# A transformer block on eight cores: three down-projection groups with early normalisation, or two with in-place output

### What is the reference?

```python
def attn(x):                       # x: 32 x 2048 x 1024, 16 heads of 64
    Q, K, V = x @ Wq + bq, x @ Wk + bk, x @ Wv + bv
    # head h reads positions with index h % 4 inside groups of 4
    scores = einsum('bnshd,bnshd->bnsh', Qs, Ks) * 64 ** -0.5
    probs = softmax(scores, axis=2)
    return scatter(probs[..., None] * Vs) @ Wo + bo

def ffn(x):                        # weights int32, times 1/127; hidden 3072
    h = silu(x @ wg.T) * (x @ wu.T)
    return h @ wd.T

x = x + layernorm(attn(layernorm(x)))
x = x + layernorm(ffn(layernorm(x)))
```

### What does the change do?

Five things change together.

- The down projection goes through two groups of four tiles (`pd` fills all 8 PSUM banks) instead of groups of 3, 3 and 2.
- The transposed, normalised tiles 0 to 3 of the next unit are made at the start of that unit, no longer between the second and third down groups. The statistics of tiles 4 to 7 move there too.
- The second residual add goes to `x_tm` in place instead of a staging tile `ostg`. SyncE issues the out store, and GpSimd's load of the next x tile waits until that store has landed.
- The residual add behind attention (`resid2`) moves from GpSimd to VectorE, and it and its statistics are no longer put off until the next quarter.
- The PSUM tile for transposes is allocated for each stage instead of once.

```diff
-            b2groups = ((0, 1, 2), (3, 4, 5), (6, 7))
...
-                      for i in range(3)]
-                for grp, g_slices in enumerate(b2groups):
+                      for i in range(4)]
+                for grp in range(2):
                     for kcc in range(HCN):
...
                         P.wait("gpsimd", ac, M[("ln4apply", j)])
-                        if u * 8 + j >= 2:
-                            P.wait("gpsimd", dos[jsl], M.get(("ostore", u * 8 + j - 2), 0))
+                        P.wait("gpsimd", vc, M[("resid2", j)])
                         P.op("gpsimd", lambda g, j=j, jsl=jsl: g.tensor_tensor(
-                            ostg[:, D * jsl:D * jsl + D], t_sb[:, D * jsl:D * jsl + D],
+                            x_tm[:, D * j:D * j + D], t_sb[:, D * jsl:D * jsl + D],
                             x_tm[:, D * j:D * j + D], ALU.add), gc)
...
-                        P.wait("gpsimd", gc, M[("resid4", j)])
-                        P.op("gpsimd", lambda g, b=b_local, n=n, rr=rr, jsl=jsl: g.dma_start(
+                        P.wait("sync", gc, M[("resid4", j)])
+                        P.op("sync", lambda sy, b=b_local, n=n, rr=rr, j=j: sy.dma_start(
                             out=out_d[b, n * 512 + rr:(n + 1) * 512:4, :],
-                            in_=ostg[:, D * jsl:D * jsl + D]), dos[jsl], 16)
+                            in_=x_tm[:, D * j:D * j + D]), dos[jsl], 16)
                         M[("ostore", u * 8 + j)] = dos[jsl].n
                         if u + 1 < n_units:
-                            emit_xload(u + 1, j, M[("resid4", j)])
-                    if u + 1 < n_units:
-                        for j in g_slices:
-                            emit_ln1_stats(j)
-                        if grp == 1:
-                            M[("rst1a", u + 1)] = emit_batch_rstd(MV, 0, 4)
-                            for j in (0, 1, 2, 3):
-                                emit_xhat_tile(j, ptr2, M[("rst1a", u + 1)],
-                                               M[("b1_done", u)])
-                        elif grp == 2:
-                            M[("rst1b", u + 1)] = emit_batch_rstd(MV, 4, 8)
+                            emit_xload(u + 1, j, (dos[jsl], M[("ostore", u * 8 + j)]))
+                    if u + 1 < n_units and grp == 0:
+                        for ji in range(4):
+                            emit_ln1_stats(ji)
+                        M[("rst1a", u + 1)] = emit_batch_rstd(MV, 0, 4)
```

In the attention part:

```diff
+                for j in (0, 1):
+                    emit_xhat_tile(j, ptrU, M[("rst1a", u)], M.get(("b1_done", u - 1), 0), b2war)
                 emit_qk_mm(0)
                 load_wqk(2)
+                for j in (2, 3):
+                    emit_xhat_tile(j, ptrU, M[("rst1a", u)], M.get(("b1_done", u - 1), 0), b2war)
+                if u > 0:
+                    for j in (4, 5, 6, 7):
+                        emit_ln1_stats(j)
+                    M[("rst1b", u)] = emit_batch_rstd(MV, 4, 8)
-                pending = []
...
-                        P.wait("gpsimd", ac, M[("ln2apply", j)])
-                        P.op("gpsimd", lambda g, j=j, jsl=jsl: g.tensor_tensor(
+                    P.wait("vector", ac, M[("ln2apply", j)])
+                    P.op("vector", lambda v, j=j, jsl=jsl: v.tensor_tensor(
                         x_tm[:, D * j:D * j + D], x_tm[:, D * j:D * j + D],
...
-                    flush_pending()
...
                         M[("ln2apply", j)] = ac.n
-                        pending.append(mk_resid2(j))
+                        emit_resid2(j)
```

More of the change, by code:

```diff
@@ L130, in build_nc @@
         y_sb = E(nc.sbuf_tensor("y_sb", [128, 4 * D], BF16))
-        ostg = E(nc.sbuf_tensor("ostg", [128, 2 * D], F32))
         silu_sb = E(nc.sbuf_tensor("silu_sb", [128, 2 * 512], F32))
@@ L166, in build_nc @@
         gc = mk("g")
-        ptr2 = E(nc.psum_tensor("ptr2", [128, 2048], BF16))
         P = Rec()
@@ L172, in build_nc, with emit_xload @@
         P.op("vector", lambda v: v.memset(eps_c[:], EPS), vc)
-        def emit_xload(un, j, war_v):
+        def emit_xload(un, j, war=None):
             b_l, hf = un // 2, un % 2
@@ L177, in emit_xload @@
             rr = j // 2
-            if war_v:
-                P.wait("gpsimd", gc, war_v)
+            if war is not None:
+                P.wait("gpsimd", war[0], war[1])
             P.op("gpsimd", lambda g, b=b_l, n=n, rr=rr, j=j: g.dma_start(
@@ L245, in build_nc @@
         for j in range(8):
-            emit_xload(0, j, 0)
+            emit_xload(0, j)
             emit_ln1_stats(j)
@@ L283, in build_nc @@
             M[("scrq", rr)] = 32 * ((rr // 2) + 1)
-        if True:
-            p_tr = (ptr2[:, 0:1024], ptr2[:, 1024:2048])
+        with nc.psum_tensor("p_tr0", [128, D], BF16) as p_tr0, \
+             nc.psum_tensor("p_tr1", [128, D], BF16) as p_tr1:
+            p_tr = (p_tr0, p_tr1)
             for wsi, (w_src, w_scr, w_key) in enumerate(
@@ L308, in build_nc @@
                     P.wait("vector", dst2[sl2])
-                    P.op("vector", lambda v, ps=ps, stg=stg: v.tensor_copy(stg, ps), vc)
+                    P.op("vector", lambda v, ps=ps, stg=stg: v.tensor_copy(stg, ps[:]), vc)
                     M[("tfE", gi)] = vc.n
@@ L337, in build_nc @@
                     P.op("vector", lambda v, ps=ps, stg=stg, r=r: v.tensor_copy(
-                        stg[:, D * r:D * r + D], ps), vc)
+                        stg[:, D * r:D * r + D], ps[:]), vc)
                 M[("wdT", dc)] = tc.n
@@ L348, in build_nc @@
         M[("ptr_evac", 1)] = vc.n
-        resid4 = {}
         for u in range(n_units):
@@ L353, in build_nc @@
             nbase = 2 * half
-            with contextlib.ExitStack() as pctx:
+            with nc.psum_tensor(f"ptr{u}", [128, 2048], BF16) as ptrU, \
+                 contextlib.ExitStack() as pctx:
                 pq = pctx.enter_context(nc.psum_tensor(f"pq{u}", [128, 512], F32))
@@ L414, in emit_qk_mm @@
                     si = (u * 4 + rr) % 2
-                    if rr == 0:
-                        P.wait("tensor", vc, M.get(("b2yevac", u - 1), 0))
                     P.wait("tensor", vc, M[("xhtile", 2 * rr + 1)])
@@ L430, in build_nc @@
                 load_wo_part(1)
+                b2war = M.get(("b2yevac", u - 1), 0)
                 if u == 0:
@@ L433, in build_nc @@
                     P.wait("vector", dst2[1])
-                    for j in (0, 1, 2, 3):
-                        emit_xhat_tile(j, ptr2, M[("rst1a", 0)], 0)
+                for j in (0, 1):
+                    emit_xhat_tile(j, ptrU, M[("rst1a", u)], M.get(("b1_done", u - 1), 0), b2war)
                 emit_qk_mm(0)
                 load_wqk(2)
-                pending = []
[L441 to L444, removed]
@@ L446, in mk_resid2 @@
-                def mk_resid2(j, u=u):
-                    def go(j=j):
-                        jsl = j % 2
-                        P.wait("gpsimd", ac, M[("ln2apply", j)])
-                        P.op("gpsimd", lambda g, j=j, jsl=jsl: g.tensor_tensor(
[L451 to L468, removed]
@@ new lines, in build_nc, with emit_resid2 @@
+                for j in (2, 3):
[4 more added lines that the diff above has]
+                    M[("rst1b", u)] = emit_batch_rstd(MV, 4, 8)
+                def emit_resid2(j, u=u):
+                    jsl = j % 2
+                    P.wait("vector", ac, M[("ln2apply", j)])
+                    P.op("vector", lambda v, j=j, jsl=jsl: v.tensor_tensor(
+                        x_tm[:, D * j:D * j + D], x_tm[:, D * j:D * j + D],
+                        t_sb[:, D * jsl:D * jsl + D], ALU.add), vc)
+                    M[("resid2", j)] = vc.n
+                    P.wait("vector", vc)
+                    xj = x_tm[:, D * j:D * j + D]
+                    P.op("vector", lambda v, xj=xj: v.bn_stats(bn2_sb[:, 0:6], xj[:, 0:512]))
+                    P.op("vector", lambda v, xj=xj: v.bn_stats(bn2_sb[:, 6:12], xj[:, 512:1024]), vc)
+                    P.wait("vector", vc)
+                    P.op("vector", lambda v, j=j: v.bn_aggr(
+                        stats[:, MV3 + 2 * j:MV3 + 2 * j + 2], bn2_sb[:, 0:12]), vc)
+                    if j == 3:
+                        M[("rst3a", u)] = emit_batch_rstd(MV3, 0, 4)
+                    elif j == 5:
+                        M[("rst3b1", u)] = emit_batch_rstd(MV3, 4, 6)
+                    elif j == 7:
+                        M[("rst3b2", u)] = emit_batch_rstd(MV3, 6, 8)
@@ L553, in build_nc @@
                         if rr < 2:
+                            b2war = M.get(("b2yevac", u - 1), 0)
                             for j in (4 + 2 * rr, 5 + 2 * rr):
-                                emit_xhat_tile(j, ptr2, M[("rst1b", u)],
-                                               M.get(("b1_done", u - 1), 0))
+                                emit_xhat_tile(j, ptrU, M[("rst1b", u)],
+                                               M.get(("b1_done", u - 1), 0), b2war)
                         if rr + 3 < 4:
```

(72 more changed lines are left out.)

### What did one profiled run look like?

The page is one execution under the profiler, slowest core; times in us unless marked ns, Lnnn a source line. Parts: engine busy times, 40 slices in busy tenths (PEclk is TensorE's granted clock), DMA queues, the critical chain, the costliest instruction groups (busy, mean ns, idle before and its releaser), DMA issues.

```text
span 3978.6 us, 36923 instructions; the slowest of 8 cores (3943.8 to 3978.6 us)
## 1 busy us (share of the span) xinstructions
PE 2752.9 (69%) x12867; PEld 1277.1 (32%) x12867; DVE 1098.6 (28%) x1972; ACT 760.2 (19%) x1441; POOL 459.2 (12%) x373
## 2 busy tenths in 40 slices
PE   0223689656994689656995589655995579845996
PEld 0122244223432334222442234222442234322442
DVE  1111421333122421324122422224112331225212
ACT  0000321123111321123111321113111221123211
POOL 1110200211011100211001200111002200112002
PEclk9999699877997699776998689876998779966999
DMA  7787122541255112541246212551235412551126
GB/s 148 169 158 175 48 64 85 177 144 40 75 156 182 53 59 75 174 154 37 75 124 199 80 48 69 176 162 32 77 103 172 135 32 85 154 170 48 64 92 184
DMA packets 224789, 442.89 MB, mean 111 GB/s; under 512 B 45880, under 2 KB 58192, under 8 KB 220000
## 3 DMA queue, kind: packets, MB, share of 16 engines
q1 hardware_dynamic: 184256, 346.10, 28.5%
q0 software_dynamic: 40352, 94.43, 10.2%
HBM read 406.90 MB, written 60.82 MB: 118 GB/s over the span
## 4 chain that ended last, share of the span: by engine, by line
PE 53%; DMA 17%; DVE 10%; ACT 8%; issue 6%; POOL 5%; DVEq 0%; ACTq 0%; SPq 0%; POOLq 0%
PE pg L694 17%; PE pu L700 16%; PE pd L760 12%; DMA ring_d<-scr_d 8%; DMA x_tm<-x 3%; ACT xh_tm L216 3%; POOL ostg L817 2%; PE ptr L225 2%; DMA xhB<-wg 2%; POOL x_tm L450 2%; PE pao L608 2%; DMA xhB<-wu 1%; DVE y_sb L773 1%; DMA qkvo<-wo 1%; PE pkv L401 1%
## 5 line engine op out<-in xcount | busy, mean ns | idle before, releaser
L760 PE MATMUL pd<-ring_d,h_sb 128*128 128x512 bf16 x3072 | 719.8, 389 | 136.7 <-DMA ring_d<-scr_d 100.2
L694 PE MATMUL pg<-xhB,ring_g 128*128 128x512 bf16 x3072 | 756.8, 391 | 7.6 <-DVE xhB L232 7.6
L700 PE MATMUL pu<-xhB,ring_u 128*128 128x512 bf16 x3072 | 728.7, 380 | 0.0
L716 DVE TENSOR_TENSOR h_sb<-silu_sb,pu 128x512 bf16<-128x512 f32 x384 | 264.0, 687 | 1097.9 <-ACT silu_sb L711 1097.9
L760 PEld LDWEIGHTS pd<-ring_d,h_sb 128*128 128x128 bf16 x3072 | 293.4, 100 | 560.4 <-issue 263.2
L711 ACT ACTIVATE silu_sb<-pg 128x512 f32<-128x512 f32 x384 | 229.3, 597 | 1134.5 <-PE pu L700 1134.4
L694 PEld LDWEIGHTS pg<-xhB,ring_g 128*128 128x128 bf16 x3072 | 307.6, 100 | 389.7 <-issue 47.8
L225 PE MATMUL ptr<-identb,xh_tm 128*128 128x128 bf16 x1024 | 115.1, 282 | 456.8 <-ACT xh_tm L216 446.8
L817 POOL TENSOR_TENSOR ostg<-t_sb,x_tm 128x1024 f32<-128x1024 f32 x64 | 150.1, 2345 | 2377.8 <-ACT t_sb L808 2366.6
L700 PEld LDWEIGHTS pu<-xhB,ring_u 128*128 128x128 bf16 x3072 | 302.0, 98 | 368.1 <-issue 10.1
L401 PE MATMUL pkv<-xhB,qkvo 128*128 128x256 bf16 x1024 | 180.4, 351 | 108.4 <-ACT k_sb L484 103.2
(11 more groups left out here) (79 smaller groups left out, 1493.1 us busy)
## 6 DMA issues: line engine op xcount, KB each, us to landing
ring_d<-scr_d SPq DMA_DIRECT2D x576, 256.0 KB, 3.1
ring_g<-scr_g SPq DMA_DIRECT2D x192, 256.0 KB, 2.6
ring_u<-scr_u SPq DMA_DIRECT2D x192, 256.0 KB, 3.0
x_tm<-x POOLq DMA_DIRECT2D x64, 512.0 KB, 8.4
qkvo<-scr_q SPq DMA_DIRECT2D x32, 1024.0 KB, 8.1
qkvo<-scr_q SPq DMA_DIRECT2D x64, 512.0 KB, 7.4
out<-ostg POOLq DMA_DIRECT2D x64, 512.0 KB, 5.3
scr_q<-qkvo SPq DMA_DIRECT2D x4, 2048.0 KB, 8.0
```

The lines of the kernel that those rows point to most:

```text
L694: P.op("tensor", lambda t, slot=slot, gsl=gsl, nt=nt, kcc=kcc, pg=pg: t.matmul(pg[:, 512 * gsl:512 * gsl + 512], ring_g[:, D * slot + 128 ...
L700: P.op("tensor", lambda t, slot=slot, gsl=gsl, nt=nt, kcc=kcc, pu=pu: t.matmul(pu[:, 512 * gsl:512 * gsl + 512], ring_u[:, D * slot + 128 ...
L716: P.op("vector", lambda v, gsl=gsl, ssl=ssl, hc=hc, nt=nt, pu=pu: v.tensor_mul(h_sb[:, D * hc + 512 * nt:D * hc + 512 * nt + 512], silu_sb ...
L760: P.op("tensor", lambda t, si2=si2, j=j, hf=hf, kcc=kcc, slot=slot, pd=pd: t.matmul(pd[si2][:, 512 * hf:512 * hf + 512], h_sb[:, D * kcc + ...
```

### How long did it take before?

| what | value |
|---|---|
| time, median of 2 runs | 3978.29 us (3976.85 to 3979.74) |
| profiled execution: its time / span of its slowest core | 3980.18 us / 3978.6 us |
| spans of the 8 cores | 3943.8 to 3978.6 us |
| TensorE matmuls busy | 2752.9 us, 69% |
| VectorE busy | 1098.6 us, 28% |
| ScalarE busy | 760.2 us, 19% |
| GpSimd busy | 459.2 us, 12% |
| HBM read / written | 406.90 MB / 60.82 MB |
| mean granted TensorE clock | 0.861 of full speed |

### What was expected?

Where the change acts, no engine's throughput is the limit: TensorE stands still on chains through other engines. 35 us for each of seven units (245 us) plus about 25 us in the last, 270 on 3978, gave 4250 us, range 4140 to 4340.

### Faster or slower?

The kernel now needs 6.1% more time.

The changed kernel takes 4231.63 us (median) against 3981.04 us for the kernel before in the same comparison: 1.061 times as long, 95% interval 1.059 to 1.064. In some executions the cores of one die or of both showed a lower granted clock (up to 4630 us); the ratios leave these out. The profiled execution has a span of 4220.8 us, 242 us more than before.

A forecast was written before the change was run, and what follows sets the result against it.

The forecast's parts named there:

- Costs removed: Down projection: TensorE's 29.9 us wait, transposes (about 4.5 us) and most of 12.5 us weight waits go; about 49 us a unit.
- The stand between the groups: Between the two down groups: add, store and issue take 9 us a tile, delaying down weights; TensorE stands about 42 us.
- The unit's start: After the last down group: store, x load and LayerNorm follow the fourth add; V projection starts near 58 us, plus 30.
- The add on VectorE: In attention: the second residual add becomes serial VectorE work, 3 us a quarter, 12 us a unit.
- The last unit: Last of eight units, without x loads: about 25 us more, against 35 us for each of the other seven.
- The other side: First group's loop paced by 2.35 us add alone: 24 us stand, second boundary free, about 3880 us; over 2% faster: 0.03.

### Why was the prediction right?

The prediction was 4250 us, slower, as a sum of stands of TensorE: two costs removed in the down projection, a serial loop put in (GpSimd adds a tile, waits until SyncE's store of it has landed, issues the next x load into the same tile, and only then adds the next), and an add moved to VectorE. The measured time is 4231.63 us against 3981.04 us (ratio 1.061, 1.059 to 1.064).

**The main cause.** The out stores are issued by SyncE, which issues all weight loads in one stream in program order. A store waits there for its add, and the weight loads behind it wait too, though their slots are free. TensorE stands 35 us between the down groups in every unit (280.6 us over the span), and waits 148.8 us over the span for attention weights at the units' starts, where it waited 49.8 us. With only the issuing engine put back to GpSimd, the changed kernel falls from 1.061 to 0.998; with only this edit, the kernel before rises to 1.057. With a staging tile for the sum put back into the changed kernel, so that the x load need not wait for the store, the issuing engine alone makes 1.045 (SyncE) against 0.975 (GpSimd). The Trainium skill, page "DMA: Bandwidth & Descriptors", section "Anatomy of one DMA — SWDGE (gpsimd) path", says that a DMA's semaphore wait happens on the issuing sequencer before dispatch. The trace agrees for SyncE: the first down weights are issued at 2701.71 us, right behind the fourth store, 32 us after TensorE finished the first group.

**Costs removed: about right.** I took 49 us a unit from the transposes, TensorE's wait for them and the third stream of down weights. With the regrouping alone (two groups, late transposes, the store and the adds as in the kernel before) the kernel takes 3773.56 us, ratio 0.942, and its down projection about 94 us instead of 140: 46 us went. Counting all 12.5 us a unit of waits for down weights as gone was too much, since 4.5 us a unit stayed (35.6 us over the span). In the changed kernel down fell from about 140 to 121 us although a stand of 35 us came in, so nearer 55 us went: the one long stand also takes the place of those small weight waits and of some 3 us of waits for evictions, which I had counted as gone too.

**The stand between the groups: mechanism right, size off.** The prediction said 9 us a tile and 42 us of stand; it is 6.2 us and 35 us. The term that was mis-sized is the store: I used the median landing of 5.3 us from the kernel before, where most stores land while weights stream beside them. In the changed kernel the loop holds the weights back, little else is in flight, and the median is 2.9 us. The issuing engine is not the reason: the last two stores of the kernel before, issued by GpSimd with nothing beside them, landed in 2.9 us too. My estimate of 1.3 us of issue was close (1.2 us). The same page of the Trainium skill fits a DMA of GpSimd's path as 2.0 us plus bytes over 436 GB/s; worked out for 512 KB that is an estimate of 3.2 us, close to the quiet 2.9 us and short of the 5.3 us under load.

**The unit's start: size right by luck, path wrong.** Predicted 58 us from the last group to the V projection, measured 57.7 us in one unit and up to 61.7 us in others; before it was 28 us. I had the last store, the x load and the LayerNorm step ending last. The chain shows the issue of the last store, then the attention weights (7.9 us), then the Q and K projections (5.7 us), then four tiles' statistics in a row (6.8 us). The x load was off the path. Two errors cancelled: the fourth add ended 31 us after the group and not 39, and what followed it took 27 us and not 19. Taking the wait for the store's landing out of the changed kernel, with a staging tile, gave only 1.6 points (4182.34 us), which shows that this part of the loop mattered less than SyncE's line.

**The add on VectorE: right, with one place left out.** I estimated 12 us a unit, and from the V projection to the first gate matmul it is 12 us more on the mean of the six middle units. With the add back on GpSimd and put off, the changed kernel takes 4114.22 us, about 16 us a unit less. The add itself is faster on VectorE, 1.23 us instead of 2.35 us. It costs because VectorE stands in line with it: in the quarter read from the trace, 16.8 us instead of 13.8 us pass from the first copy out of PSUM to the softmax maximum. The gate and up stretch is 3 to 4 us longer as well, which the prediction left out, and with the add on GpSimd it falls back to 187.7 us.

**The last unit: too small.** I added 25 us. The last unit grew from 428 to 469 us: 41 us. It has no transposes for a next unit, so the kernel before had no 30 us wait there to lose, and four tiles instead of two are finished after the last matmul (35 us instead of 19).

**How it adds up.** Slowest cores: start-up -3 us, first unit +39, six units of 454.9 us before and 482.5 us after +165, last unit +41; together 242 us. By parts, in points of the ratio: regrouping -5.8, store part (sum in place, store issued by SyncE, x load behind the store's landing) +8.7, add on VectorE +3.2, together +6.1. The regrouping counts as one part, with the PSUM tile for transposes in it. Two errors of the prediction made it too slow, the stand (7 us a unit) and the costs removed (6 us a unit); two made it too fast, the gate and up stretch (3 to 4 us a unit) and the last unit (16 us). They partly cancelled, so that the total came within 20 us is in part luck.

**The other side.** The strongest way to a faster kernel was that the loop would go at the pace of the adds and the unit's start would be free. It is worth having been named: with the store part undone the changed kernel is faster than the kernel before (3893.97 us, 0.975). It did not need a loop at the pace of the adds alone, and the unit's start was not free: the V projection still started 15 us later than in the kernel before. Both halves of the store part kept it from happening: with only the issuer put back the ratio is 0.998, with only the staging tile 1.045.

### What carries over to other kernels?

In this kernel the engine that issues the prefetches must not wait for late results, and the same question is worth asking of any other. Give a store that depends on a long chain to an engine whose own next work depends on the same chain, and look at what stands behind it in the issuing stream rather than at how long the transfer takes. A regrouping that saves traffic and a change of who issues what should be measured apart: here one gained 5.8 points and the other cost 8.7. Moving an operation to a faster engine can lose, as here, when that engine's later work does not need it but must wait behind it.

### What did the runs show that I had not expected?

- The landing of the same 512 KB store ranges with what runs beside it: median 2.9 to 3.1 us where it holds back the weights, 4.1 to 5.3 us where weights stream, 4.0 us from SyncE with x loads beside it; single waits of GpSimd for one reached 9.3 us. The figure from the busy trace was too long for the quieter one.
- Putting the store back on GpSimd without the staging tile brings out the next line: the statistics of the first group's new x tiles, in order on VectorE, delayed the second group's evictions by 7 to 14 us in each of seven units. These add up to 82 us, next to the roughly 95 us between this kernel (0.998) and the one that has the staging tile too (0.975).
- A faster loop need not help much: with the staging tile and the store still issued by SyncE, the loop took 4.0 us a tile instead of 6.2 us, but the stand shrank by only 4 us. The last store is issued some 7 us earlier, and the first weights then need 6.0 us instead of 3.5 us to reach TensorE, beside the x loads.
